# A conditioned LSTM with a modulated residual layer: another plan of PSUM banks, a scan of three elements, and the full states made on GpSimd

### What is the reference?

```python
def step(carry, xw_t):
    prev_h, prev_c = carry
    a = xw_t + prev_h @ Wh            # [8, 256] @ [256, 1024]
    i = sigmoid(a[:, :H]); f = sigmoid(a[:, H:2*H]); o = sigmoid(a[:, 2*H:3*H]); g = tanh(a[:, 3*H:])
    next_c = f * prev_c + i * g
    next_h = o * tanh(next_c)
    return (next_h, next_c), next_h
...
x = x + lstm(x, cond, Wx, Wh, b)
# second layer: modulated by cond, demodulated by d
ys = cond / 16
d = rsqrt((ys * ys) @ (weight * weight) + EPS)
out = x + ((x * ys[:, None, :]) @ weight) * d[:, None, :]
```

### What does the change do?

The forget gate of a block parity and the first half of its output gate now share a bank `fo_ps[q]`, whose first product of a block clears it, so the four memsets and the waits on them go, and so do TensorE's waits on `forget_ready` before the side products of `F`; a wait on `forget_ready` comes in ahead of the output gate's products of every step. The recurrence has another order of matmuls. The scan has three elements for a sequence in place of four, and multiplies before it adds. `kept` has one wait in place of three, and the first `cell` waits for `kept_ready` ahead of `ig_ready`. `hidden` moves from VectorE to GpSimd, and `hidden_lo` waits for it and for `hi_made`. The warm-up matmuls write other banks.

```diff
@@ -113,7 +113,7 @@
         o_sb = sb("o_sb", [P, 2, D])
 
 
-        SLOTS = 4
+        SLOTS = 3
         scan_in = [sb(f"scan_in{q}", [P, KC, 2, SLOTS * N]) for q in range(2)]
         cells = [sb(f"cells{q}", [P, KC, SLOTS * N]) for q in range(2)]
         forget = [sb(f"forget{q}", [P, KC, N]) for q in range(2)]
@@ -127,16 +127,15 @@
 
 
         ig_ps = [[pb(f"ig_ps{q}{h}", [P, 4, BT, N]) for h in HALVES] for q in range(2)]
-        f_ps = pb("f_ps", [P, 2 * KC, BT, N])
-        o_ps = [pb(f"o_ps{q}", [P, 4, BT, N]) for q in range(2)]
+        fo_ps = [pb(f"fo_ps{q}", [P, 4, BT, N]) for q in range(2)]
+        spare_ps = pb("spare_ps", [P, 512])
         side_ps = pb("side_ps", [P, 512])
         y_ps = side_ps[:, 0:D]
         xT_ps = side_ps[:, D:D + KC * P]
         r_ps = side_ps[:, D:D + KC * P]
-        free_ps = ig_ps[1][1][:].rearrange("p a t s -> p (a t s)")
-        condT_ps = free_ps[:, 0:KC * N].rearrange("p (k s) -> p k s", k=KC)
-        max_row_ps = free_ps[0:1, P:2 * P]
-        max_all_ps = free_ps[:, 2 * P:2 * P + 1]
+        condT_ps = spare_ps[:, 0:KC * N].rearrange("p (k s) -> p k s", k=KC)
+        max_row_ps = spare_ps[0:1, P:2 * P]
+        max_all_ps = spare_ps[:, 2 * P:2 * P + 1]
 
         x_loaded = [sem(f"x_loaded{q}") for q in range(2)]
         wx_loaded = [sem(f"wx_loaded{k}") for k in range(KC)]
@@ -195,7 +194,6 @@
         forget_ready = sem("forget_ready")
         ig_ready = [sem(f"ig_ready{h}") for h in HALVES]
         kept_ready = sem("kept_ready")
-        f_zeroed = sem("f_zeroed")
         o1_read = sem("o1_read")
         c_ready = [sem(f"c_ready{h}") for h in HALVES]
         tc_ready = [sem(f"tc_ready{h}") for h in HALVES]
@@ -223,10 +221,16 @@
         y_late_ps = [y_ps[:, 0:P], ig_ps[0][0][:, 0].rearrange("p t s -> p (t s)")]
 
         def o_at(q, h):
-            return o_ps[q][:, 0] if h == 0 else ig_ps[q][0][:, 2]
+            return fo_ps[q][:, KC] if h == 0 else ig_ps[q][0][:, 2]
 
         def slot(scan, i):
             return scan[..., i:SLOTS * N:SLOTS]
+
+        def gates_of(scan, h):
+
+            flat = scan[:, h].rearrange("p d s -> p (d s)")
+            first, apart = SLOTS - 1, SLOTS * N - 1
+            return flat[:, first:first + 2 * apart].rearrange("p (g x) -> p g x", g=2)[:, :, 0:SLOTS * (N - 1) + 1:SLOTS]
 
         def by_step(rows):
             return rows[:].rearrange("p k (t s) -> p k t s", s=N)
@@ -301,11 +305,11 @@
             def step(n, s):
                 t, q, r = n * BT + s, n % 2, s % 2
                 act.wait_ge(f_summed, t)
-                nc.scalar.activation(forget[r][:], f_ps[:, KC * q:KC * q + KC, s, :], ACT.Sigmoid,
+                nc.scalar.activation(forget[r][:], fo_ps[q][:, 0:KC, s, :], ACT.Sigmoid,
                                      scale=unscale_reg).then_inc(forget_ready, 1)
                 for h in HALVES:
                     act.wait_ge(ig_summed[h], t)
-                    nc.scalar.activation(slot(scan_in[r][:, h], 2), ig_ps[q][h][:, 0:2, s, :], ACT.Tanh,
+                    nc.scalar.activation(gates_of(scan_in[r], h), ig_ps[q][h][:, 0:2, s, :], ACT.Tanh,
                                          scale=unscale_reg).then_inc(ig_ready[h], 1)
                 for h in HALVES:
                     act.wait_ge(o_summed[h], t)
@@ -382,8 +386,7 @@
             dve.wait_ge(scan_set, 2)
             for q in range(2):
                 nc.vector.memset(slot(scan_in[q][:, :, 0], 1), 1.0).then_inc(scan_set, 1)
-                nc.vector.memset(slot(scan_in[q][:, :, 1], 1), 1.0).then_inc(scan_set, 1)
-                nc.vector.memset(slot(scan_in[q][:, :, 1], 3), 1.0).then_inc(scan_set, 1)
+                nc.vector.memset(slot(scan_in[q][:, :, 1], 0), 1.0).then_inc(scan_set, 1)
 
             dve.wait_ge(condT_ready, 1)
             nc.vector.tensor_scalar(ys[:], condT_ps, float(D) ** -0.5, None, ALU.mult).then_inc(ys_ready, 1)
@@ -436,19 +439,17 @@
 
                 r = t % 2
                 dve.wait_ge(forget_ready, t + 1)
-                if t > 0:
-                    for h in HALVES:
-                        dve.wait_ge(c_ready[h], t)
-                nc.vector.tensor_tensor(slot(scan_in[r][:, :, 0], 3), forget[r][:], slot(cells[r][:], 3),
+                nc.vector.tensor_tensor(slot(scan_in[r][:, :, 1], 2), forget[r][:], slot(cells[r][:], 2),
                                         ALU.mult).then_inc(kept_ready, 1)
 
             def cell(t, h):
 
                 r = t % 2
+                if h == 0:
+                    dve.wait_ge(kept_ready, t + 1)
                 dve.wait_ge(ig_ready[h], t + 1)
-                dve.wait_ge(kept_ready, t + 1)
                 nc.vector.tensor_tensor_scan(cells[1 - r][:, h], scan_in[r][:, h, 0], scan_in[r][:, h, 1], 0.0,
-                                             ALU.add, ALU.mult).then_inc(c_ready[h], 1)
+                                             ALU.mult, ALU.add).then_inc(c_ready[h], 1)
 
             def hidden_hi(t, h):
 
@@ -456,22 +457,11 @@
                 dve.wait_ge(tc_ready[h], t + 1)
                 nc.vector.tensor_tensor(H_hi[h][:, w, w, :], so[r][:, h, :], tc[r][h][:], ALU.mult).then_inc(hi_made[h], 1)
 
-            def hidden(t, h):
-
-                r = t % 2
-                nc.vector.tensor_tensor(H_all[:, t // BT % 2, h, t % BT, :], so[r][:, h, :], tc[r][h][:],
-                                        ALU.mult).then_inc(full_made[h], 1)
-
-            def zero_forget(n, piece):
-
-                w = KC * P // 4
-                dead = f_ps[:, KC * (n % 2):KC * (n % 2) + KC].rearrange("p k t s -> p (k t s)")
-                nc.vector.memset(dead[:, piece * w:(piece + 1) * w], 0.0).then_inc(f_zeroed, 1)
-
             def hidden_lo(t, h):
 
                 w = (t + 1) % WIN
                 dve.wait_ge(full_made[h], t + 1)
+                dve.wait_ge(hi_made[h], t + 1)
                 nc.vector.tensor_tensor(H_lo[h][:, w, w, :], H_all[:, t // BT % 2, h, t % BT, :], H_hi[h][:, w, w, :],
                                         ALU.subtract).then_inc(lo_made[h], 1)
 
@@ -574,21 +564,15 @@
             def step(n, s):
                 t = n * BT + s
                 kept(t)
-                if 0 < n < NB - 1 and s < 4:
-                    zero_forget(n + 1, s)
                 for h in HALVES:
                     cell(t, h)
                     if t == 0 and h == 0:
                         dve.wait_ge(hi_ready[1], 1)
                         split_lo(1, fog_cols, scale_w)
                 if t == NB * BT - 1:
-                    for h in HALVES:
-                        dve.wait_ge(tc_ready[h], NB * BT)
-                        hidden(t, h)
                     return
                 for h in HALVES:
                     hidden_hi(t, h)
-                    hidden(t, h)
                 for h in HALVES:
                     hidden_lo(t, h)
                 if t == 0:
@@ -658,6 +642,17 @@
             done(nc.gpsimd.tensor_tensor(bias_rest[third, :], bias_rest[third, :], bias_parts[third, :], ALU.subtract))
             nc.gpsimd.tensor_copy(bias_parts[third, :], bias_rest[third, :]).then_inc(bias_ready, 1)
 
+            def hidden(t, h):
+
+                r = t % 2
+                pool.wait_ge(tc_ready[h], t + 1)
+                nc.gpsimd.tensor_tensor(H_all[:, t // BT % 2, h, t % BT, :], so[r][:, h, :], tc[r][h][:],
+                                        ALU.mult).then_inc(full_made[h], 1)
+
+            for t in range(NB * BT):
+                for h in HALVES:
+                    hidden(t, h)
+
 
         @block.tensor
         def _(pe):
@@ -673,12 +668,12 @@
             def gate_at(q, h, gate):
 
                 block = (0, 3, 1, 2)[gate]
-                to = (ig_ps[q][h][:, 0], ig_ps[q][h][:, 1], f_ps[:, KC * q + h], o_at(q, h))[gate]
+                to = (ig_ps[q][h][:, 1], ig_ps[q][h][:, 0], fo_ps[q][:, h], o_at(q, h))[gate]
                 return to, slice(block * HID + h * P, block * HID + h * P + P), block * KC + h
 
             def opens_bank(h, gate):
 
-                return gate == I or (gate == O and h == 0)
+                return gate == I or (gate == F and h == 0)
 
             CHUNKS = ((0, I), (0, G), (0, F), (1, F), (1, I), (1, G), (0, O), (1, O))
 
@@ -730,12 +725,10 @@
                     ins.then_inc(demod_turned, 1)
                 if n == NB - 1:
 
-                    warm_up(1, o_ps[0])
+                    warm_up(1, spare_ps)
                 if n + 1 < NB:
                     if s == 0:
                         pe.wait_ge(XT_ready, n + 2)
-                    if CHUNKS[s // KC][1] == F or s >= BT // 2 and CHUNKS[s - BT // 2][1] == F:
-                        pe.wait_ge(forget_ready, n * BT + s + 1)
                     gates_from_x(n + 1, *CHUNKS[s // KC], s % KC)
                     if s >= BT // 2:
                         if n == 0 and s == BT // 2:
@@ -786,8 +779,6 @@
                     pe.wait_ge(lo_ready[0], 2)
                     pe.wait_ge(f_rescaled, 1)
```

(60 more changed lines are left out.)

### Where does the old version spend its time?

One profiled execution on the slowest core, in us unless ns is written; L12 is line 12 of the kernel. 1 busy time (PEld: TensorE's weight loads), 2 busy tenths in 40 slices (PEclk: granted clock), 3 DMA queues, 4 the chain that ended last, 5 costly groups with the idle time before them and its releaser, 6 DMA issues.

```text
span 522.7 us, 31740 instructions
## 1 busy us (share of the span) xinstructions
PE 484.4 (93%) x13145; PEld 432.9 (83%) x13145; DVE 348.3 (67%) x2539; ACT 296.7 (57%) x1869; POOL 7.3 (1%) x19
## 2 busy tenths in 40 slices
PE   8899999989999899999989999899999999999896
PEld 5888888879888788888889888888888889888775
DVE  6576666666666766666676666766666666666665
ACT  3656565565555556565565655655565565655553
POOL 5000000000000000000000000000000000000000
PEclk9999999999999999999999999999999999999999
DMA  6000000000000000000000000000000000000000
GB/s 212 14 4 4 4 24 4 4 24 4 23 4 23 4 5 24 3 25 4 3 25 4 24 4 21 7 4 24 4 23 4 4 23 4 13 5 14 4 4 23
DMA packets 5664, 8.60 MB, mean 16 GB/s; under 512 B 624, under 2 KB 5008, under 8 KB 5520
## 3 DMA queue, kind: packets, MB, share of 16 engines
q1 hardware_dynamic: 5360, 6.44, 4.2%
q10 hardware_dynamic: 160, 0.14, 0.1%
HBM read 4.48 MB, written 2.10 MB: 13 GB/s over the span
## 4 chain that ended last, share of the span: by engine, by line
PE 69%; ACT 17%; DVE 8%; issue 5%; DVEq 0%
PE ig_ps L771 32%; PE f_ps L771 22%; ACT tc L316 7%; ACT scan_in L308 6%; DVE H_hi L457 6%; ACT so L312 4%; PE f_ps L688 4%; PE o_ps L771 2%; PE side_ps L703 2%; PE ig_ps L688 1%; PE o_ps L688 1%; PE side_ps L668 1%; DVE cells L450 1%; PE side_ps L707 1%; PE o_ps L865 0%
## 5 line engine op out<-in xcount | busy, mean ns | idle before, releaser
L771 PE MATMUL ig_ps<-H_hi,wh_hi 128*128 128x32 f16 x2550 | 264.6, 178 | 0.0
L771 PE MATMUL ig_ps<-H_hi,wh_lo 128*128 128x32 f16 x2550 | 230.8, 176 | 0.0
L771 PE MATMUL ig_ps<-H_lo,wh_hi 128*128 128x32 f16 x2550 | 192.1, 176 | 0.0
L771 PEld LDWEIGHTS ig_ps<-H_hi,wh_hi 128*128 128x128 f16 x2550 | 178.2, 96 | 0.0
L771 PEld LDWEIGHTS ig_ps<-H_hi,wh_lo 128*128 128x128 f16 x2550 | 162.7, 96 | 0.0
L304 ACT ACTIVATE forget<-f_ps 128x16 f32<-128x16 f32 x255 | 46.7, 183 | 192.2 <-PE f_ps L771 192.2
L771 PE MATMUL f_ps<-H_hi,wh_hi 128*128 128x32 f16 x1020 | 118.2, 179 | 31.8 <-DVE H_hi L457 19.8
L771 PEld LDWEIGHTS f_ps<-H_hi,wh_hi 128*128 128x128 f16 x1020 | 73.7, 96 | 79.0 <-DVE H_hi L457 42.0
L771 PEld LDWEIGHTS ig_ps<-H_lo,wh_hi 128*128 128x128 f16 x2550 | 130.8, 96 | 0.0
L442 DVE TENSOR_TENSOR scan_in<-forget,cells 128x16 f32<-128x16 f32 x256 | 49.2, 192 | 107.8 <-ACT forget L304 106.9
L771 PE MATMUL f_ps<-H_hi,wh_lo 128*128 128x32 f16 x1020 | 115.4, 176 | 0.0
(11 more groups left out here) (132 smaller groups left out, 669.6 us busy)
## 6 DMA issues: line engine op xcount, KB each, us to landing
out_dram<-o_sb SPq DMA_DIRECT2D x16, 128.0 KB, 2.3
x_in<-in_x_dram SPq DMA_DIRECT2D x15, 128.0 KB, 3.0
wh_sb<-in_L_cond_Wh_dram SPq DMA_DIRECT2D x2, 512.0 KB, 4.5
wx_sb<-in_L_cond_Wx_dram SPq DMA_DIRECT2D x2, 512.0 KB, 6.1
w_sb<-in_L_cond_weight_dram SPq DMA_DIRECT2D x1, 256.0 KB, 6.6
x_in<-in_x_dram ACTq DMA_DIRECT2D x1, 128.0 KB, 5.3
bias_rows<-in_L_cond_b_dram SPq DMA_DIRECT2D x3, 4.0 KB
cond_sb<-in_cond_dram ACTq DMA_DIRECT2D x1, 8.0 KB
```

Of the source, the lines that this page charges most:

```text
L771: return nc.tensor.matmul(to[:, window, :], w[:, k, cols], part[k][:, s % WIN], start=False, stop=True, skip_group_check=True)
```

### What were the times without the change?

| | before |
|---|---|
| time, median of 3 runs | 524.53 us (524.52 to 525.37) |
| the profiled execution | 524.57 us, span 522.7 us |
| granted TensorE clock, mean | 0.997 |
| TensorE matmul / weight load busy | 484.4 us (93%) / 432.9 us (83%) |
| VectorE busy | 348.3 us (67%), 2539 instructions |
| ScalarE busy | 296.7 us (57%) |
| GpSimd busy | 7.3 us (1%), 19 instructions |
| chain that ended last | PE 69%, ACT 17%, DVE 8%, issue 5% |

### Faster or slower?

Change in run time: -3.8%.

The changed kernel takes 504.36 us (median of 4 runs, 503.85 to 506.18) against 524.81 us before: a ratio of 0.9615, 95% interval 0.9588 to 0.9642, 20.5 us less. The forecast was 534 us.

A forecast was written before the change was run, and what follows sets the result against it. The prediction took one loop through TensorE, ScalarE and VectorE, 1.94 us a step, as the bound. 0.06 us a step, 15 us, less 5.4 us for memsets and scan made 10 us more: 534 us, range 522 to 548 us.

The forecast's parts named there:

- the balance of the loop: Recurrence loop of 1.94 us a step: 15 us more for full state and extra matmul, less 5.4 us.
- the larger question: Full state on GpSimd, needed by H_lo's second half: TensorE's queue held 0.02 to 0.1 us before the last forget products.
- its sentence on the other side: GpSimd under 0.15 us, TensorE never waits for H_lo, shorter waits give 0.01 to 0.02 us a step: 521 us; faster 0.18.
- the 0.14 us against 0.05 us on TensorE: TensorE's start after H_hi in the four steps after each memset, against other steps; those steps some 0.05 us longer.
- GpSimd's full states: Full states on GpSimd: start 0.1 us later, 0.2 us work; with the extra matmul 0.06 us a step, 15 us.
- a slack of 0.03 us: Kernel before, H_lo's second half to TensorE's use of it: 0.03 us spare after a hand-over of 0.05.
- the freed VectorE wins nothing: VectorE without the full states: no gain, as its second H_hi waits for tanh, not for the first H_all.
- The extra matmul: Forget sum on TensorE ready after 20 matmuls instead of 19, at 0.025 us each: 6.4 us if nothing else is late.
- The scan of three: VectorE's scan with 8 elements fewer of 32: an estimated 0.01 us a step, 2.6 us less.
- The steps behind the memsets: Four steps of a block after each memset, some 0.05 us longer: 56 of them give back 2.8 us.

### Why was the prediction wrong?

The prediction said 534 us, slower; the kernel takes 504.4 us instead of 524.8.

**The main cause, missed.** The change writes the first scan's waits in another order: first the one for `kept_ready` (VectorE's own product `f * c`), then the one for the tanh of i and g. The kernel before carried the tanh's wait on the scan and had the wait for `kept_ready`, the later of the two, as an instruction of its own; from the end of `kept` to the start of the scan it took 103 ns, and 35 ns after. This hop is on the loop in all 256 steps. With the old wait order put back alone the changed kernel took 517.8 instead of 504.4 us; with the new wait order and the matmul order that goes with it put alone into the kernel before, that took 511.1 instead of 524.7 us. So 13.5 of the 20.5 us are this. It is less than 68 ns a step, because H_lo's second half waits for the second tanh and not for `kept`, and could come earlier by part of it only: a normal step got 47 ns. The step that failed is the balance of the loop: the prediction called the full state the larger question and read no row of the hop from `kept` to the scan, so its sum has no term for the new wait order, and only its sentence on the other side has 0.01 to 0.02 us a step for shorter waits. It had the two lines of the diff, and the 0.14 us against 0.05 us on TensorE showed the same thing, a late semaphore waited for by an instruction of its own, but it was read as the cost of the memsets and not carried over to VectorE.

**GpSimd's full states, mis-sized.** The prediction let GpSimd start 0.1 us after the tanh and work 0.2 us, and it started after 0.08 us and worked 0.203 us. It had H_lo's second half end 0.51 us after the second tanh, against 0.47 us before, read a slack of 0.03 us ahead of TensorE's products with it, and made of a delay there of 0.02 to 0.1 us a loss of 0.06 us a step, 15 us, the extra matmul included. The slack was not there: in the kernel before TensorE already took these products 57 ns after H_lo's end, as soon as it starts after H_hi. But the delay was hardly there either: GpSimd starts 77 ns after the tanh, where VectorE came to the full state only after 117 ns, as H_hi's second half went first, and that makes up for its slower 203 against 159 ns. H_lo ends 481 ns after the tanh instead of 478. With the full states back on VectorE the changed kernel took 501.15 us, 3.2 us less, of which 1 us is 4 ns a step; the rest lies in ten single steps in which VectorE stood 0.25 to 0.34 us ahead of an H_lo, behind the separate wait for `hi_made` that came with the move. This and the 1.9 us of the extra matmul make 5.1 us, 0.02 us a step, the low end of the term. That the freed VectorE wins nothing held: H_hi's second half waits for its tanh either way.

**The extra matmul, mis-sized.** One matmul more ahead of the forget sum was priced at its 0.025 us, 6.4 us, within the term above. The matmul order put alone into the kernel before cost 1.9 us. The added pair stands where TensorE had a hole of 22 ns waiting for H_lo, so a normal step grew by 2 ns; in the four steps of a block behind the memsets there was no hole, and they grew by 24 ns.

**The scan of three, mis-sized.** 2.6 us were forecast, from 0.001 us an element; alone it was 8.05 us. The scan went from 225 to 207 ns and the product `kept`, which writes the same slots, from 192 to 183 ns. If the 8 elements alone make the scan's difference, they cost 2.2 ns each; the order of multiply and add changed with them. The Trainium skill (page "DVE: opcode table, instruction layouts, handler registers and perf-mode slots", section "6. Datapath and trigger behaviour") says that the built-in program of this scan runs at half throughput. With the 0.96 GHz of VectorE in its page "Trainium Kernel Development and Optimization", section "NeuronCore Architecture", two cycles an element are an estimated 2.1 ns. The measured 2.2 ns agree with this.

**The steps behind the memsets, right.** 2.8 us were forecast. In the kernel before, steps 1 to 4 of a block took 1.99 us and the others 1.94; after, all take 1.87. No run took the memsets out alone; the term is from the two traces.

**The sum by runs.** From 524.7: 13.6 us by the two orders (511.1), then 10.0 us by the scan of three, the memsets, the bank plan and the waits that went with them (501.15), then 3.2 us back for GpSimd (504.4). The forecast rise was the 15 us for GpSimd and the matmul, of which 5.1 us were measured, and no term for the wait order's 13.5 us stood against it.

### What carries over to other kernels?

Where an instruction on the critical loop has two waits, see which of them becomes an instruction of its own, and write them so that the semaphore which comes last rides on the instruction; here the wrong one of the two cost 68 ns a time. This pays in full only if the separate wait is met well before, which may need the other engine's order changed too: neither order change alone gave what both together did. Before an instruction is moved to another engine because its own is busy, look whether anything waits for it there, and what it waits behind. Here it fitted into a gap on VectorE, GpSimd's earlier start made up for its slower work to within 4 ns a step, and the move cost 3 us, most of it in a few single steps behind the wait that came with it.

### What was not expected of the hardware?

- A wait as an instruction of its own is recorded at 21 ns on VectorE and 51 ns on TensorE, but the start of the next instruction is later by 68 ns (103 against 35) and 0.09 us (0.14 against 0.05), if it is the late one. If its semaphore has long been met, as that of `ig_ready` in the changed kernel (recorded 71 ns before `kept` ends), the hop is 35 ns.
- GpSimd takes 203 ns for a product of 8 elements a partition where VectorE takes 159, and 0.08 us to start after ScalarE's end where VectorE takes 0.03 to 0.04. It did not stretch when VectorE worked beside it: all 512 took 202 to 206 ns.
- VectorE stands for 0.15 to 0.37 us more in a few single steps, with the semaphores it waits for set. Steps from block 1 on that took over 0.1 us more than the median: 10 in the changed kernel, 11 with the old wait order, 8 in the kernel before, 3 with the new wait order in it, none with the full states on VectorE in the changed one. They go roughly with the number of VectorE's separate waits in the same traces (823, 1079, 824, 568, 313), but their places follow the count of instructions: in these five traces and the three others, each time the instruction that starts late is at most one away from number 64, 192, 320 and so on of VectorE's recorded instructions (counted from 0), every 128th. Most of these places cost nothing, among them, from block 1 on, all 20 of the changed kernel's with the full states on VectorE. What happens at them, no run here tells.
